# Silu, reordered expert sums, earlier weight loads, and filler matmuls in the prologue of a one-layer transformer kernel

## The diff under test

Weights: eight staging buffers, all loaded ahead of the first exchange, as are the tokens of group 1 and the down weights; all low parts are made before group 0 begins. Feed-forward: Silu on ScalarE and one multiplication on VectorE, for Tanh and two operations. The copy of the middle part of q and k goes from VectorE to ScalarE. The first ten down units go through all tiles of the shared expert, then all tiles of the first routed one. Gates 1 to 5 move from between the gate and up blocks to the next group's maxima (in the last group, ahead of its sums), and the router's exponential behind the last Silu. The norm, transposes and projections of the next group start one to three blocks earlier, and the last two tiles of the second norm are transposed after the projections. Constants are set at the start of VectorE's program. TensorE gets matmuls whose result, in bank 5, nobody reads.

```diff
-        w_stage = [flat[...]... for i in range(4)]
+        w_stage = [flat[...]... for i in range(8)]
...
         def between(j):
-            return {0: [("ctx", 4)], 1: [("norm1", 2)], 2: [("x1", 0), ("norm1", 3)], 3: [("x1", 1), ("norm1", 4)],
-                    4: [("x1", 2), ("norm2", 3)], 5: [("x1", 3), ("norm2", 4)], 6: [("x1", 4)], 7: [("x2", 3)], 8: [("x2", 4)],
-                    9: [("qk", 0), ("qk", 1)], 10: [("qk", 2), ("qk", 3)], 11: [("qk", 4), ("qk", 5)],
-                    13: [("router", 0)], 15: [("logits", 0), ("gates", 0)], 16: [("gates", 1)], 17: [("gates", 2)],
-                    18: [("gates", 3)], 19: [("gates", 4)], 20: [("gates", 5)]}.get(j, [])
+            return {0: [("ctx", 4), ("norm1", 2)], 1: [("x1", 0), ("norm1", 3)], 2: [("x1", 1), ("norm1", 4)],
+                    3: [("x1", 2), ("norm2", 3)], 4: [("x1", 3), ("norm2", 4)], 5: [("x1", 4)],
+                    6: [("qk", 0), ("qk", 1)], 7: [("qk", 2), ("qk", 3)], 8: [("qk", 4), ("qk", 5)],
+                    9: [("x2", 3)], 10: [("x2", 4)], 13: [("router", 0)], 15: [("logits", 0), ("gates", 0)]}.get(j, [])
+        def among_maxima(s):
+            return [("gates", s + 1)] if s < 5 else []
...
+            if u < FIRST:
+                return v % T, v // T, bank
+            return v // 2, v % 2 + 2, bank
...
+            for i in range(4, 8):
+                sp.dma_start(w_stage[i], a["w_split"][i]).then_inc(w_loaded[i], 16)
+            load_tokens(1)
+            sp.dma_start(w_down[:], a["w_down"]).then_inc(down_loaded, 16)
             exchange(0)
-            for i in range(4, 8):
-                sp.wait_ge(w_split, i - 3)
-                sp.dma_start(w_stage[i % 4], a["w_split"][i]).then_inc(w_loaded[i % 4], 16)
-            sp.dma_start(w_down[:], a["w_down"]).then_inc(down_loaded, 16)
...
+            def mid_qk(n, i):
+                qk_sub.wait(act, n, i + 1)
+                nc.scalar.activation(qk_part(i, 1), qk_rest_of(i), ACT.Copy).then_inc(qk_mid.handle, 1)
...
-                nc.scalar.activation(th[:, j % 2], ps[:, GU_BANKS[j % 3][0], 0:HALF], ACT.Tanh, scale=0.5
-                                     ).then_inc(tanh_done.handle, 1)
+                nc.scalar.activation(sg[:, j % 2], ps[:, GU_BANKS[j % 3][0], 0:HALF], ACT.Silu
+                                     ).then_inc(silu_done.handle, 1)
...
-                v.scalar_tensor_tensor(hg[:, j % 2], th[:, j % 2], 1.0, ps[:, bg, 0:HALF], ALU.add, ALU.mult
-                                       ).then_inc(hg_done.handle, 1)
...
-                v.tensor_tensor(hid[:, ec, HALF * hf:HALF * (hf + 1)], hg[:, j % 2], ps[:, bu, 0:HALF], ALU.mult
-                                ).then_inc(hid_done.handle, 1)
+                v.tensor_tensor(hid[:, ec, HALF * hf:HALF * (hf + 1)], sg[:, j % 2], ps[:, GU_BANKS[j % 3][1], 0:HALF],
+                                ALU.mult).then_inc(hid_done.handle, 1)
...
+            low_weights(0)
             for k in range(4):
                 quantise(0, k)
...
-            low_weights(0)
...
                 split_qk(0, i)
-                if i % 2:
-                    low_weights(1 + i // 2)
+            for i in range(1, 8):
+                low_weights(i)
...
                     maxima(g, s)
+                    if not first:
+                        for _, k in among_maxima(s):
+                            gates(g - 1, k)
                 neg_low(g)
                 values(g)
-                if first:
-                    for i in range(4, 8):
-                        low_weights(i)
...
             group(G - 1, left=0)
+            for k in range(1, 6):
+                gates(G - 1, k)
             for u in range(E * T):
                 combine(G - 1, u, tail=True)
...
+            def keep_busy(times, tile=ident):
+                for _ in range(times):
+                    mm(ps[:, 5, 0:P], tile[:], tile[:], start=True, stop=True)
+            pe.wait_ge(zeros_ready, 1)
+            keep_busy(4, mx)
             pe.wait_ge(tab_loaded, 32)
...
             ins.then_inc(tab_mm, 1)
+            keep_busy(10, mx)
             pe.wait_ge(small_loaded, 16 * 5)
             conv(0)
             pe.wait_ge(tab_ready, 1)
+            keep_busy(26)
             for t in range(T):
+                if t >= 2:
+                    keep_busy(3)
                 turn_x1(0, t)
+            keep_busy(4)
             x1_split.wait(pe, 0)
             pe.wait_ge(w_split, 1)
             for i in range(2 * QKC):
+                if i >= 2 and i % 2 == 0:
+                    keep_busy(3)
                 qk(0, i)
             pe.wait_ge(tables_in, 16 * 4)
             pe.wait_ge(k_tail_in, 16)
+            keep_busy(50)
...
                     scores_by_query(g, s)
+                    if first:
+                        keep_busy(2)
```

More of the change, by code:

```diff
@@ L120, in build @@
         prob_i = [flat[:, (8 + i) * S:(9 + i) * S] for i in range(2)]
-        pos_in = flat[:, 3700:3700 + D]
         CT0 = EC // 2 * COLS - NB * QUADS * P
         ctxt = flat[:, CT0:CT0 + NB * QUADS * P].rearrange("p (b t c) -> p b t c", b=NB, t=QUADS)
-        w_stage = [flat[:, i * 2 * WPIECE:(i + 1) * 2 * WPIECE].rearrange("p (k c) -> p k c", k=2) for i in range(4)]
+        w_stage = [flat[:, i * 2 * WPIECE:(i + 1) * 2 * WPIECE].rearrange("p (k c) -> p k c", k=2) for i in range(8)]
         qk_rest_txt = sb("qk_rest_txt", [P, NB, TXT])
@@ L128, in build @@
         rsum = sb("rsum", [P, HEADS])
-        th = sb("th", [P, 2, HALF])
-        hg = sb("hg", [P, 2, HALF])
+        sg = sb("sg", [P, 2, HALF])
         rt = sb("rt", [P, 8, T, 3])
         logits = sb("logits", [4, T * P])
-        alpha_t = flat[0:NORD, 4580:4580 + HEADS]
-        cheb = flat[0:NORD, 4600:4600 + NORD * S]
-        q_tab = flat[0:HEADS, 5600:5600 + 3 * NORD * PAD // 2].bitcast(BF16).rearrange("h (n c) -> h n c", c=PAD)
+        xn2_flat = xn[1][:].rearrange("p t c -> p (t c)")
+        cheb = xn2_flat[0:NORD, 0:NORD * S]
+        alpha_t = xn2_flat[0:NORD, NORD * S:NORD * S + HEADS]
+        pos_in = xn2_flat[:, NORD * S + HEADS:NORD * S + HEADS + D]
+        q_tab = q_stack[0:HEADS].rearrange("r h c -> r (h c)")[:, 0:3 * NORD * PAD].rearrange("h (n c) -> h n c", c=PAD)
         q_tab_rest = h2[0:HEADS].rearrange("h t d -> h (t d)")[:, 0:NORD * S]
-        w_loaded = [sem(f"w_loaded{i}") for i in range(4)]
+        w_loaded = [sem(f"w_loaded{i}") for i in range(8)]
         w_high, w_split = sem("w_high"), sem("w_split")
         small_loaded, late_loaded, down_loaded = sem("small_loaded"), sem("late_loaded"), sem("down_loaded")
-        clear_done, consts_ready, eps_ready, pos_ready = sem("clear_done"), sem("consts_ready"), sem("eps_ready"), sem("pos_ready")
+        zeros_ready, clear_done, consts_ready, eps_ready, pos_ready = sem("zeros_ready"), sem("clear_done"), sem("consts_ready"), sem("eps_ready"), sem("pos_ready")
         tab_loaded, tab_mm, tab_part, tab_ready = sem("tab_loaded"), sem("tab_mm"), sem("tab_part"), sem("tab_ready")
@@ L165, in build @@
         r_copied, r_turned = count("r_copied", 1), count("r_turned", 1)
-        r_mm, r_z, r_exp, r_step = count("r_mm", 1), count("r_z", 1), count("r_exp", 1), count("r_step", 8)
-        gu_done, (tanh_done, hg_done, hid_done) = count("gu_done", 4 * EC), (count(n, 2 * EC) for n in ("tanh_done", "hg_done", "hid_done"))
+        r_mm, r_z, r_exp, r_step = count("r_mm", 1), count("r_z", 1), count("r_exp", 1), count("r_step", 9)
+        gu_done, (silu_done, hid_done) = count("gu_done", 4 * EC), (count(n, 2 * EC) for n in ("silu_done", "hid_done"))
         down_done, comb_done, out_stored = count("down_done", E * T), count("comb_done", E * T), count("out_stored", 16 * (1 + NB))
@@ L218, in unit, with added_before @@
                 bank = 2 if u < WITH_VALUES - 1 else 7 if u < WITH_VALUES + len(SLOT) else 5 if u == E * T - 2 else 2
-            return v // 2, v % 2 + 2 * (u // FIRST), bank
+            if u < FIRST:
+                return v % T, v // T, bank
+            return v // 2, v % 2 + 2, bank
+        def added_before(u):
+            t, e, _ = unit(u)
+            return next(i for i in range(u) if unit(i)[:2] == (t, e - 1)) + 1
         def unit_after(s):
@@ L339, in group @@
                     exchange(g + 1)
-            load_tokens(1)
             group(0, first=True)
@@ L430, in keep_tokens @@
                 if not (isinstance(n, int) and n == 0):
-                    comb_done.wait(act, n - 1, FIRST - 1)
+                    comb_done.wait(act, n - 1, T)
                 quant.wait(act, n)
@@ L460, in router_exp, with silu @@
                 nc.scalar.activation(rt[:, 1], rt[:, 0], ACT.Exp, scale=-1.0).then_inc(r_exp.handle, 1)
-            def tanh(g, j):
+            def silu(g, j):
                 gu_done.wait(act, g, 2 * j + 1)
                 if j >= 2:
-                    hg_done.wait(act, g, j - 1)
-                nc.scalar.activation(th[:, j % 2], ps[:, GU_BANKS[j % 3][0], 0:HALF], ACT.Tanh, scale=0.5
```

(63 more changed lines are left out.)

## The computation

```python
h = concat([patch_embed(x) + pos_emb, quantised_embedding[x_txt]], axis=1)   # (32, 25 + 128, 192)
h = h + attn(layernorm(h))      # 12 heads of 16, a Chebyshev bias per head added to the scores, softmax
h = h + ffn(layernorm(h))

def ffn(x):
    shared = (silu(x @ shared_gate) * (x @ shared_up)) @ shared_down         # 192 -> 384 -> 192
    p = sigmoid(x @ router_w + routing_bias)                                 # 3 experts
    scores, idx = top_k(p, 2); scores = scores / scores.sum(-1)
    routed = [(silu(x @ gate[e]) * (x @ up[e])) @ down[e] for e in range(3)]
    return shared + sum(weight_of(e, scores, idx) * routed[e] for e in range(3))
```

## The kernel as it stood

| | |
|---|---|
| median of three runs | 868.7 us (867.75 to 869.08) |
| profiled execution, own time | 868.46 us |
| its span | 866.6 us |
| mean granted TensorE clock | 0.958 |
| TensorE matmul busy | 806.0 us (93%), 7156 instructions |
| VectorE busy | 630.3 us (73%), 1777 instructions |
| ScalarE busy | 263.1 us (30%), 641 instructions |
| GpSimd busy | 125.3 us (14%), 174 instructions |

### One profiled run, no edit

The page is one execution under the profiler, slowest core; times in us unless marked ns, Lnnn a source line. Parts: engine busy times, 40 slices in busy tenths (PEclk is TensorE's granted clock), DMA queues, the critical chain, the costliest instruction groups (busy, mean ns, idle before and its releaser), DMA issues.

```text
span 866.6 us, 19983 instructions
## 1 busy us (share of the span) xinstructions
PE 806.0 (93%) x7156; PEld 670.4 (77%) x7156; DVE 630.3 (73%) x1777; ACT 263.1 (30%) x641; POOL 125.3 (14%) x174
## 2 busy tenths in 40 slices
PE   3658899999989999999989999899998999999998
PEld 2435799858977788878888589786897778986998
DVE  5646897678875897758866788567887589765863
ACT  2223441143303442133311533024330344215230
POOL 2302120210202210211202102021020221010000
PEclk8558999999999999999999999899999999999999
DMA  7261022100401013000220104010040001300000
GB/s 222 78 225 41 2 69 69 41 20 5 137 3 41 24 31 108 16 27 22 79 61 22 38 4 124 16 41 20 4 138 2 23 23 44 95 5 20 5 1 22
DMA packets 36784, 42.64 MB, mean 49 GB/s; under 512 B 9335, under 2 KB 33815, under 8 KB 36509
## 3 DMA queue, kind: packets, MB, share of 16 engines
q1 hardware_dynamic: 35163, 38.21, 14.5%
q0 software_dynamic: 1536, 3.15, 1.3%
HBM read 13.47 MB, written 4.27 MB: 20 GB/s over the span
## 4 chain that ended last, share of the span: by engine, by line
PE 75%; DVE 16%; issue 5%; DMA 1%; ACT 1%; SPq 1%; POOL 1%; DVEq 0%; ACTq 0%; POOLq 0%
PE ps L846 32%; PE ps L991 20%; PE ps L899 7%; PE ps L902 4%; PE ps L929 4%; DVE hg L690 3%; PE ps L925 3%; DVE xn L579 2%; PE ps L940 1%; PE ps L852 1%; DVE x1t L589 1%; DVE x1t L588 1%; PE ps L890 1%; DVE hid L694 1%; DVE stats L566 1%
## 5 line engine op out<-in xcount | busy, mean ns | idle before, releaser
L846 PE MATMUL ps<-x2t,w_hi 128*128 128x320 f32 (+2 forms) x1200 | 302.1, 316 | 0.9 <-DVE x2t L589 0.9
L846 PE MATMUL ps<-x2t,w_lo 128*128 128x320 f32 (+2 forms) x800 | 240.6, 310 | 0.0
L846 PEld LDWEIGHTS ps<-x2t,w_hi 128*128 128x128 f32 (+1 forms) x1200 | 202.1, 185 | 5.2 <-issue 1.2
L991 PE MATMUL ps<-w_down,hid 128*128 128x192 f32 x960 | 193.4, 343 | 6.1 <-DVE hid L694 5.6
L991 PEld LDWEIGHTS ps<-w_down,hid 128*128 128x128 f32 x960 | 155.3, 192 | 18.5 <-DVE hid L694 6.8
L846 PEld LDWEIGHTS ps<-x2t,w_lo 128*128 128x128 f32 (+1 forms) x800 | 148.1, 185 | 2.3
L466 ACT ACTIVATE th<-ps 128x320 f32<-128x320 f32 x192 | 83.9, 437 | 137.8 <-PE ps L846 136.9
L690 DVE SCALAR_TENSOR_TENSOR hg<-th,ps 128x320 f32<-128x320 f32 x192 | 93.0, 484 | 30.2 <-ACT th L466 27.0
L694 DVE TENSOR_TENSOR hid<-hg,ps 128x320 f32<-128x320 f32 x192 | 93.6, 487 | 20.0 <-PE ps L846 0.5
L448 ACT ACTIVATE hid<-ps 128x612 f32<-128x612 f32 x96 | 65.4, 681 | 110.5 <-PE ps L902 110.5
L612 DVE TENSOR_REDUCE mx<-ps 128x4 f32<-128x612 f32 x96 | 76.2, 793 | 27.0 <-PE ps L902 21.9
(11 more groups left out here) (111 smaller groups left out, 1003.8 us busy)
## 6 DMA issues: line engine op xcount, KB each, us to landing
q_stack<-qk_parts SPq DMA_DIRECT2D x48, 160.0 KB, 3.1
k_stack<-qk_parts SPq DMA_DIRECT2D x48, 160.0 KB, 3.0
q_stack<-qk_parts SPq DMA_DIRECT2D x48, 80.0 KB, 2.1
k_stack<-qk_parts SPq DMA_DIRECT2D x48, 80.0 KB, 2.1
hid<-in_w_split SPq DMA_DIRECT2D x8, 458.0 KB, 6.3
patches<-in_patches SPq DMA_DIRECT2D x8, 384.0 KB, 3.0
out<-h SPq DMA_DIRECT2D x8, 384.0 KB
w_down<-in_w_down SPq DMA_DIRECT2D x1, 1152.0 KB, 11.1
```

Of the source, the lines that this page charges most:

```text
L846: ins = mm(out, l, r, start=(i == 0), stop=(i == 4))
L991: ins = mm(ps[:, bank, 0:D], hid[:, CH * e + c, P * t:P * (t + 1)], w_down[:, CH * e + c], start=(c == 0), stop=(c == CH - 1))
```

## Measured

The kernel now needs 0.67% more time.

The changed kernel takes 873.92 us (median of five runs, 872.35 to 877.96) against 868.70 us before (867.07 to 869.54); the ratio is 1.0067, with a 95% interval of 1.0047 to 1.0087. The profiled execution was the slowest of the five: 877.96 us, span 875.4 us.

A forecast was written before the change was run, and what follows sets the result against it. TensorE was taken to bound the kernel from the second group on, a chain through DMA, VectorE, ScalarE and half-clock TensorE before that; 868.7 - 11.5 (prologue) - 10 (later groups) + 2 (end) gave about 849 us, range 836 to 861.

The forecast's parts named there:

- the prologue: Prologue and first group: weight splits off the chain, a faster clock, weights landing before the exchange; about 11.5 us saved.
- the later groups: Seven groups after the first: Silu, copies moved to ScalarE, earlier norms and projections; 10 us saved.
- the end: Between the last hidden block and the last sums: gates, with an exponential ahead of them; 2 us lost.
- the 5.6 us: Ahead of the down products: TensorE's wait for hidden values, cited beside VectorE's 26 us of chain in the later-groups saving.
- hold the clock: Prologue, 20 to 60 us: fillers lift the half clock; projection blocks save 3.5 us, with the transposes 4 us.
- That the weights would no longer get in the exchange's way: Prologue: second half of the weights and the down weights land before the exchange, not under it; 1 us saved.
- The 4.56 us of weight splitting: Ahead of the second scores: it goes, but the maxima's store and reload stands behind it; 3 us saved.
- The rival that was named: Gates and Silu/exponential switches cost about 3 us per group, fillers delay matmuls; near 875 us; slower overall: chance 0.06.

## Review

### Why the prediction was wrong

**Main cause of the outcome.** The kernel is 5 us slower because the fillers moved the head of the hardware loop to a bad place in TensorE's instruction stream. With three more of the same filler matmuls, and nothing else, the changed kernel takes 852.1 us instead of 873.9; with four fillers in its prologue the old kernel takes 879.2 us, and with seven 856.7, instead of 869.6. At each of five back jumps TensorE runs what it has of the block of instructions with the loop's head and then stands until the next block is there. In the changed kernel it had two weight loads and two matmuls to run and stood for 2.2 to 2.5 us, behind a first wait of 1.4 to 1.5 us; in the old one 19 loads and matmuls, and 1.2 to 1.8 us behind 1.0 to 1.5 us. The longer wait took the clock to half behind all five jumps, instead of two.

The traces show the blocks on their way. At every jump of the six profiled executions, 30 in all, a transfer of 16 KB of instructions starts 2.6 to 3.2 us ahead of TensorE's first work behind the jump and ends 1.7 to 1.9 us ahead of it; another starts 0.2 to 0.9 us behind that first work. Where TensorE stands a second time, it goes on 2.3 to 2.9 us after this second transfer began. From the first jump to the second there are 10 such transfers where the loop is badly placed and 9 where it is not.

The time from the end of one group's gate and up blocks to the next group's, read from the profiled executions, separates the jump from the change (the last column holds means of groups 2 to 6):

| | group 1, no jump | groups 2 to 6, a jump each |
|---|---|---|
| old kernel | 98.8 us | 102.3 us |
| changed kernel | 97.4 us | 104.2 us |
| old kernel, seven fillers | 98.8 us | 100.1 us |
| changed kernel, three more fillers | 97.4 us | 99.1 us |

Of the 5.1 us per jump between the second and the fourth row 2.5 us is idle time (waits of 19.3 us in five jumps against 6.9 us), and the rest is put down to work at half clock (granted clock 0.97 to 0.98 in each stretch with a jump, for 1.00). By the medians the change itself saves 4.6 us (852.1 against 856.7, both loops well placed), its loop's place costs 21.8 us, and that of the old kernel cost 12.9 us. Together that is 4.3 us slower; 5.2 us was measured, against other runs of the old kernel. In the two profiled executions, 8.8 us apart, group 0 ends 1.8 us sooner, groups 1 to 7 take 8.3 us longer (708.4 us for 700.1), and what follows takes 2.3 us longer (25.2 us for 22.9).

The Trainium skill, "Runtime: NRT & Kernel Launch", section "Instruction fetch mechanics", says that instructions come in blocks of 256, and that a taken branch out of the current window waits for a fetch of its target block. By that, as an estimate, the 133 fillers, 532 instructions, move the loop's head by two blocks and 20 instructions; the change also drops three waits ahead of the loop and adds one, which leaves 18 if a wait is one instruction. The traces agree to within one: the old kernel got through 15 loads and matmuls more before it stood, and two waits lie between them in the program.

**The step that failed first: no term for the jump.** The prediction summed the prologue, the later groups and the end, and took the fillers as work in a waiting engine. It had no term for what 532 more instructions do to the code behind them. The old page showed the sign: TensorE standing 6.7 us in five waits for "issue" ahead of the scores, beside five waits of 5.6 us for the hidden values, in a loop with five back jumps. The 6.7 us were left out, and the 5.6 us were taken for exposed work of VectorE. Both stood at the jumps: groups 1 and 7, to which no jump leads, begin without a wait in every trace. After the change the same two waits were 12.1 and 7.2 us, and groups 2 to 6 took 104.2 us each for 102.3. The other terms were off as well: without the jump's part the change is worth 4.6 us, where the sum had 19.5 us.

**The prologue, 11.5 us predicted.** Group 0 ended 1.8 us sooner. The fillers did hold the clock at 1.00 from 20 to 40 us, and a block of projections fell from 2.52 to 1.43 us, so that the exchange of q and k began 3.9 us sooner. But it is paced by one queue that issues 24 transfers at about 0.6 us each; it took 16.8 us for 15.5, with 3.0 MB of weights now loaded just ahead of it (a DMA share of 1.03 from 20 to 40 us, for 0.28), and its last transfer landed after 4.5 us instead of 3.2. The first scores started 1.3 us sooner. That the weights would no longer get in the exchange's way, worth 1 us, had the wrong sign; that these loads slowed it is read from their order, and was not tried alone. The 4.56 us of weight splitting did leave the chain, but the fillers among the scores and the store and reload of the maxima filled its place: the second scores started 1.6 us sooner in all, 0.2 us more than the first. The fillers as such gave nothing: with eight of them in place of 136, the loop at the same good place, the kernel took 850.2 us against 852.1, with ranges that overlap.

**The later groups, 10 us predicted.** VectorE did leave the chain: it has 121 us less to do and waits for TensorE. But the gain was smaller. Group 1, which has no jump ahead of it, became 1.4 us shorter; with the loop well placed in both kernels a group with a jump became 1.0 us shorter, and group 7 0.7 us longer (90.3 us for 89.6). From the end of group 0's gate and up blocks to the end of group 7's that makes 5.9 us (683.0 us for 688.9). Which part of the change gave them, and what made group 7 longer, was not tried. The 5.6 us that TensorE was thought to wait for hidden values were not VectorE's to give back: at the first jump of the changed kernel 16 KB of instructions are under way from 237.54 to 238.79 us, the last hidden product ends at 239.72 us, and TensorE starts at 240.58 us, though it asks there for 18 of the 24 hidden products only.

**The end, 2 us predicted.** TensorE stood 1.97 us behind the gates, and all that follows the last gate and up block took 2.3 us longer, about as forecast.

**The rival that was named** (the gates and table loads push VectorE or ScalarE past TensorE, 875 us) came near the measured time by another way. The table load is there, 1.28 us at each group's end, but with the group's end untouched and twelve instructions added ahead of the loop the kernel took 852.1 us. Fillers did delay real matmuls, among the first scores, but with eight of them in place of 136 the kernel was only 1.9 us faster.

### What to carry to other kernels

Where a hardware loop's head is fetched anew at each back jump, any instruction added ahead of the loop is a change to the loop: look for waits for "issue" whose count is that of the back jumps, count the instructions between the jump and the stop, and see whether a transfer of instructions is under way at the stop. Then shift the loop's head by a few harmless instructions and time that, before the rest of a change is judged; here twelve instructions were worth 22 us, and the whole rewrite 4.6. Fillers that hold the clock gave nothing here, where a queue of transfers, and not the matmuls, set when the next stage began.

### What the runs showed of the hardware

- Idle time at a jump also costs clock behind it. In the profiled executions waits of 3.6 to 4.0 us in all, a short burst of work between them, were followed by half clock each time (ten jumps); of the old kernel's 2.2 to 3.3 us the longest and one of the shorter were; the single waits of 1.0 to 1.6 us of the well placed loops never were. Six matmuls of a down product then took up to 2.29 us for 1.24.
- Where TensorE stood a second time, it went on 2.8 to 3.3 us after its first work behind the jump in the changed kernel and in the old one with four fillers (240.58 to 243.65 us and 243.80 to 246.87 us at the first jump), and 2.6 to 3.2 us after it in the old one, whatever it had got through in between.
- A transfer of 16 KB of instructions took 0.9 to 1.4 us at the jumps, but TensorE's first work came only 1.7 to 1.9 us after its end.
- Even with its head well placed a jump costs: groups with one take 99.1 us against 97.4 in the changed kernel, 100.1 against 98.8 in the old one.
